# Two row tiles instead of three, rows loaded by halves of the heads, one projection of q and k for batch 0, and new orders

### What is the reference?

```python
x = L0_attn_x                                    # 32 x 256 x 128, float32
xn = layernorm(x)
out = x + attention(xn, wq, wk, wv, wo) + ffn(xn, Wg, We_gate, We_up, We_down, Ws_gate, Ws_up, Ws_down, Wsg)

# attention: 16 heads of 8, rotary embedding (RoPE) of q and k by pairs of neighbouring dims
or_ = xr * c - xi * s;  oi_ = xr * s + xi * c    # xr = x[..., 0::2], xi = x[..., 1::2]
scores = einsum('bqhd,bkhd->bhqk', xq, xk) / sqrt(8)
out = einsum('bhqk,bkhd->bqhd', softmax(scores), xv);  out = einsum('bso,ho->bsh', out, wo)

# ffn: 16 experts of 64, the top 2 by gate, and a shared expert of 256 behind a sigmoid gate
g = einsum('td,ehd->teh', xt, We_gate);  u = einsum('td,ehd->teh', xt, We_up)
y_all = einsum('teh,edh->ted', silu(g) * u, We_down)   # then the two picked, weighted
y = y + sigmoid(xt @ Wsg.T) * ((silu(xt @ Ws_gate.T) * (xt @ Ws_up.T)) @ Ws_down.T)
```

### Which lines change?

- Row tiles go from three to two; the gate tiles stay at three. The paddings of the third row tile on GpSimd go (pad.2.0 and pad.2.1). Rows of batch 2 take the tile of batch 0, rows of batch 3 that of batch 1.
- Rows are loaded by halves of the heads. A half waits for the main steps of the same half of the batch that held the tile, and scan of a half waits for that half alone. Each half has as many DMA issues as the whole had before, with half of the bytes each.
- The second, swapped projection of batch 0 goes, with its weight columns: wqk is 256 columns wide instead of 512. Batch 0 takes the shuffle as the others do, with the product by sin on VectorE.
- x of batch 1 is loaded in front of the tables (cos, sin, the weights of v and gates) instead of behind them.
- The orders of all engines are new. The number of warm products stays 44.

The diff, cut to its core:

```diff
-DEPTH = 3
+ROW_TILES = 2
+GATE_TILES = 3
...
-SWAPPED_ON_PE = (0,)
...
-                  ("wqk", 4 * D), ("wgu", CHUNKS * 2 * P), ("wo", D), ("wd", CHUNKS * D)):
+                  ("wqk", 2 * D), ("wgu", CHUNKS * 2 * P), ("wo", D), ("wd", CHUNKS * D)):
...
 PE_ORDER = """
-warm.0 warm.1 warm.2 warm.3 warm.4 warm.5 warm.6 warm.7 warm.8 warm.9 xnT.0 warm.12 warm.10 warm.13 warm.11
-warm.14 warm.15 vg.0 rope.0.0 warm.16 rope.0.1 xnT.1 warm.17 warm.18 warm.19 up.0 up.1 rope.1.0 vg.1 gates_b.0.3
-gates_b.0.0 up.2 gates_b.0.1 gates_b.0.4 up.3 xnT.2 up.4 gates_b.0.2 up.5 rope.2.0 up.6 up.7 vg.2 scan.0.0
-scan.0.1 up.8 scan.0.2 warm.20 warm.21 scan.0.3 up.9 scan.0.4 scan.0.5 down.0 down.1 scan.0.6 up.10 scan.0.7
-up.11 scan.0.8 down.2 max.0.0 down.3 down.4 scan.0.9 scan.0.10 up.12 xnT.3 scan.0.11 up.13 scan.0.12 scan.0.13
-down.5 main.0.0 main.0.1 scan.0.14 down.6 scan.0.15 main.0.2 down.7 scan.1.0 main.0.3 main.0.4 scan.1.1 up.14
...
+warm.0 warm.1 warm.2 warm.3 warm.4 warm.5 warm.6 warm.7 warm.8 warm.9 warm.12 xnT.0 warm.10 warm.13 warm.11
+warm.14 rope.0 vg.0 xnT.1 warm.15 vg.1 warm.16 warm.17 rope.1 up.0 up.1 gates_b.0.3 gates_b.0.0 warm.18
+gates_b.0.1 warm.19 up.2 xnT.2 up.3 gates_b.0.4 gates_b.0.2 warm.20 warm.21 up.4 up.5 rope.2 up.6 up.7 vg.2
+scan.0.0 up.8 scan.0.1 scan.0.2 down.0 up.9 down.1 scan.0.3 up.10 scan.0.4 down.2 scan.0.5 down.3 scan.0.6 up.11
+down.4 scan.0.7 up.12 scan.0.8 max.0.0 down.5 down.6 scan.0.9 scan.0.10 xnT.3 down.7 scan.0.11 scan.0.12 up.13
+scan.0.13 main.0.0 scan.0.14 down.8 main.0.1 scan.0.15 main.0.2 down.9 main.0.3 max.0.1 main.0.4 rope.3 main.0.5
+scan.1.0 up.14 main.0.6 up.15 main.0.7 scan.1.1 scan.1.2 pv.0.0 scan.1.3 scan.1.4 up.16 scan.1.5 main.0.8
+scan.1.6 up.17 scan.1.7 down.10 main.0.9 down.11 scan.1.8 scan.1.9 up.18 main.0.10 main.0.11 scan.1.10 up.19
+max.1.0 down.12 main.0.12 scan.1.11 main.0.13 scan.1.12 up.20 scan.1.13 main.0.14 main.0.15 scan.1.14 up.21
+scan.1.15 down.13 main.1.0 scan.2.0 main.1.1 max.1.1 pv.0.1 scan.2.1 scan.2.2 main.1.2 main.1.3 up.22 scan.2.3
+main.1.4 main.1.5 scan.2.4 down.14 scan.2.5 main.1.6 scan.2.6 vg.3 scan.2.7 main.1.7 scan.2.8 up.23 max.2.0
...
-norm.0.0 norm.0.1 xn.0 split_wqk norm.1.0 norm.1.1 rope.0.0 gating.0.0 rope.0.1 gating.0.1 parts.0.0 gating.0.2
-split.0 parts.0.2 norm.2.0 gating.0.3 norm.2.1 parts.0.4 gating.0.4 gating.0.5 gating.0.6 rope.1.0 gating.1.0
-hidden_u.0 norm.3.0 hidden_u.1 gating.1.1 hidden_u.2 hidden_u.3 gating.1.2 gating.1.3 gating.1.4 gating.1.5
-hidden_u.4 norm.3.1 gating.1.6 hidden_u.5 rope.2.0 hidden_u.6 hidden_u.7 scan.0.0 scan.0.1 scan.0.2 scan.0.3
-hidden_u.8 scan.0.4 scan.0.5 hidden_u.9 scan.0.6 scan.0.7 act.10 scan.0.8 act.11 max.0.0 hidden_u.10 hidden_u.11
...
+split.0 gating.0.3 gating.0.4 parts.0.2 gating.0.5 gating.0.6 norm.2.0 parts.0.4 norm.2.1 hidden_u.0 rope.1
+hidden_u.1 norm.3.0 hidden_u.2 gating.1.0 norm.3.1 gating.1.1 gating.1.2 hidden_u.3 gating.1.3 hidden_u.4
+hidden_u.5 rope.2 hidden_u.6 gating.1.4 scan.0.0 gating.1.5 hidden_u.7 scan.0.1 hidden_u.8 scan.0.2 gating.1.6
+hidden_u.9 scan.0.3 scan.0.4 act.10 scan.0.5 hidden_u.10 scan.0.6 scan.0.7 act.11 scan.0.8 max.0.0 hidden_u.11
...
-store_parts.0 load_rows.0 store_parts.1 load_rows.1 send_gates.1 send_shift.0.0.1 load_gates.1 send_shift.0.1.1
-store_parts.2 load_rows.2 send_shift.1.0.1 store_parts.3 send_shift.1.1.1 load_rows.3 send_shift.2.0.1
-send_gates.2 load_gates.2 send_shift.2.1.1 send_shift.3.0.1 store_out.0 send_gates.3 send_shift.3.1.1
-load_gates.3 store_out.1 store_out.2 store_out.3
+store_parts.0 load_rows.0.0 store_parts.1 load_rows.0.1 load_rows.1.0 send_gates.1 send_shift.0.0.1 load_gates.1
+send_shift.0.1.1 load_rows.1.1 store_parts.2 load_rows.2.0 send_shift.1.0.1 load_rows.2.1 store_parts.3
+send_shift.1.1.1 load_rows.3.0 send_gates.2 send_shift.2.0.1 load_gates.2 send_shift.2.1.1 load_rows.3.1
+send_gates.3 send_shift.3.0.1 store_out.0 load_gates.3 send_shift.3.1.1 store_out.1 store_out.2 store_out.3
 """
...
+
+            if b >= ROW_TILES:
+                of_half = range(half * HALF_HEADS, (half + 1) * HALF_HEADS)
+                eng.wait_ge(a_filled, max(A_INDEX["main", b - ROW_TILES, s] for s in of_half) + 1)
+
         def send_shift(eng, b, half, r):

             if r == 0:
                 eng.wait_ge(shift_high_done, HALVES * b + half + 1)
             else:
                 eng.wait_ge(v_free, V_INDEX["max", b, half] + 1)
-            if b >= DEPTH:
-                eng.wait_ge(a_filled, A_INDEX["main", b - DEPTH, H - 1] + 1)
-            to = qrows[b % DEPTH][SCAN_ROWS + r:SCAN_ROWS + r + 1, half * HALF_HEADS:(half + 1) * HALF_HEADS, :]
+            wait_rows_read(eng, b, half)
+            to = qrows[b % ROW_TILES][SCAN_ROWS + r:SCAN_ROWS + r + 1, half * HALF_HEADS:(half + 1) * HALF_HEADS, :]
             eng.dma_start(to.rearrange("r h (t c) -> r (h t) c", t=T), shift[:, half, r, :])\
                 .then_inc(shift_loaded[b][half], 16)

@@ -470,13 +478,13 @@
                     last.then_inc(a_filled, 1)
                 elif name == "rope":

-                    b, swapped = index
+                    (b,) = index
                     pe.wait_ge(xnT_done, b + 1)
                     if b == 0:
                         pe.wait_ge(wqk_split, 1)
-                    dst = v_fill("rope", b, swapped)
+                    dst = v_fill("rope", b)
                     for m in range(2):
-                        last = project(dst[:, m * S:(m + 1) * S], [w[:, 2 * m + swapped, :] for w in wqk],
+                        last = project(dst[:, m * S:(m + 1) * S], [w[:, m, :] for w in wqk],
                                        [part[:, b, :] for part in xnT])
                     last.then_inc(v_filled, 1)
...
-                        pe.wait_ge(rows_loaded[b], 16 * ROW_DMAS)
+                    if s % HALF_HEADS == 0:
+                        pe.wait_ge(rows_loaded[b][s // HALF_HEADS], 16 * ROW_DMAS)
                     dst = v_fill("scan", b, s)
...
             def split_wqk():
-                high, low = (w[:, 0:4 * D] for w in weights)
+                high, low = (w[:, 0:2 * D] for w in weights)
...
                 elif name == "rope":
-                    b, swapped = index
-                    src = filled("rope", b, swapped)[:, :].rearrange("p (m s) -> p m s", m=2)
+                    (b,) = index
+                    src = filled("rope", b)[:, :].rearrange("p (m s) -> p m s", m=2)
                     if b > 0:

                         dve.wait_ge(parts_done, b)
                     if b == 0:
                         dve.wait_ge(consts_loaded, 16)
-                    if b not in SWAPPED_ON_PE:
-
-                        v.stream_shuffle(rope_s[:, :, :].rearrange("p m s -> p (m s)"), src.rearrange("p m s -> p (m s)"),
-                                         SWAP).then_inc(swap_done, 1)
-                    term, by = ((rope_c, cos), (rope_s, sin))[swapped]
-                    v.tensor_tensor(term[:, :, :], src, by.unsqueeze(1).to_broadcast([P, 2, S]), ALU.mult)\
+
+                    v.stream_shuffle(rope_s[:, :, :].rearrange("p m s -> p (m s)"), src.rearrange("p m s -> p (m s)"),
+                                     SWAP).then_inc(swap_done, 1)
+                    v.tensor_tensor(rope_c[:, :, :], src, cos.unsqueeze(1).to_broadcast([P, 2, S]), ALU.mult)\
                         .then_inc(v_free, 1)
+                elif name == "sin":
+                    (b,) = index
...
             dma(const[:, 0:ident_end], consts[:, 0:ident_end]).then_inc(ident_loaded, 16)
             dma(const[:, wqk_at:wgu_at], consts[:, wqk_at:wgu_at]).then_inc(wqk_loaded, 16)
+            dma(xin[:, 1:2, :, :], tokens(x[1:2])).then_inc(x_second_loaded, 16)
             dma(const[:, ident_end:wqk_at], consts[:, ident_end:wqk_at]).then_inc(consts_loaded, 16)
-            dma(xin[:, 1:2, :, :], tokens(x[1:2])).then_inc(x_second_loaded, 16)
...
                 elif name == "load_rows":
-                    (b,) = index
+                    b, half = index
                     sp.wait_ge(parts_stored[b], 16)
-                    if b < DEPTH:
+                    if b < ROW_TILES:
                         sp.wait_ge(rows_padded[b], 2)
-                    else:
-
-                        sp.wait_ge(a_filled, A_INDEX["main", b - DEPTH, H - 1] + 1)
+                    wait_rows_read(sp, b, half)
                     for first, n, at, apart, each in ROW_LOADS:
-                        src = parts_dram[b, first:first + 2 * n].rearrange("(m j) (d h) c -> (j d) m (h c)", m=2, h=H)
+                        src = parts_dram[b, first:first + 2 * n]\
+                            .rearrange("(m j) (d g h) c -> g (j d) m (h c)", m=2, g=HALVES, h=HALF_HEADS)[half]
                         end = at + apart * (n * HD // each - 1) + 1
                         for i in range(each):
-                            dst = rows[b % DEPTH][at + i:end + i:apart]
```

(87 more changed lines are left out.)

30 lines of the change are left out of this document (16 added, 14 removed).

### Where does the old version spend its time?

How to read it: one execution, slowest core, us unless ns; L and a number is a source line. 1 busy time by engine, 2 the same in 40 slices (tenths; PEclk the granted TensorE clock), 3 DMA queues, 4 the chain that set the end, 5 groups by cost and what they waited for, 6 DMA issues and landing times.

```text
span 122.8 us, 3249 instructions; the slowest of 8 cores (121.8 to 122.8 us)
## 1 busy us (share of the span) xinstructions
PE 116.4 (95%) x1132; PEld 97.6 (79%) x1132; DVE 94.4 (77%) x271; ACT 77.3 (63%) x194; POOL 60.2 (49%) x76
## 2 busy tenths in 40 slices
PE   6896899999999999999999999999999999999990
...
GB/s 64 146 285 306 244 141 35 203 152 96 167 7 93 243 177 9 192 72 3 0 131 168 93 8 3 147 237 10 0 0 8 44 7 69 251 69 8 43 43 43
DMA packets 7692, 12.34 MB, mean 100 GB/s; under 512 B 1660, under 2 KB 5884, under 8 KB 6908
## 3 DMA queue, kind: packets, MB, share of 16 engines
...
q10 hardware_dynamic: 256, 0.03, 0.2%
...
HBM read 9.91 MB, written 2.15 MB: 98 GB/s over the span
## 4 chain that ended last, share of the span: by engine, by line
PE 88%; DVE 5%; DMA 2%; issue 1%; POOL 1%; ACT 1%; DVEq 0%
PE gu_bank L449 23%; PE y_bank L606 15%; PE pv_bank L550 12%; PE v_bank L523 12%; PE a_bank L513 12%; PE a_bank L502 4%; PE v_bank L449 2%; DMA xin<-x 2%; PE y_bank L458 2%; PE v_bank L579 1%; PE v_bank L562 1%; PE a_bank L490 1%; PE a_bank L469 1%; PE v_bank L532 1%; PE a_bank L570 1%
## 5 line engine op out<-in xcount | busy, mean ns | idle before, releaser
L1015 POOL TENSOR_TENSOR hidden<-hidden,gates_b 128x256 f32<-128x256 f32 x40 | 28.1, 732 | 41.8 <-DMA gates_b<-gates_dram 41.8
L720 ACT ACTIVATE probs<-a_bank 128x512 f32<-128x512 f32 x64 | 36.1, 595 | 14.8 <-PE a_bank L513 14.5
L897 DVE TENSOR_REDUCE neg_max<-v_bank 128x2 f32<-128x512 f32 x64 | 42.2, 684 | 1.4 <-PE v_bank L523 0.6
L449 PE MATMUL gu_bank<-xnT_high,weights_high 128*128 128x256 f32 x80 | 25.4, 318 | 0.5 <-DVE weights_low L422 0.5
L523 PE MATMUL v_bank<-rows 123*128 123x256 bf16 x128 | 23.3, 274 | 0.0
L449 PE MATMUL gu_bank<-xnT_low,weights_high 128*128 128x256 f32 x80 | 22.6, 282 | 0.0
L449 PE MATMUL gu_bank<-xnT_high,weights_low 128*128 128x256 f32 x80 | 22.5, 281 | 0.0
L606 PE MATMUL y_bank<-const,hidden 128*128 128x128 f32 x160 | 22.2, 274 | 0.0
L513 PE MATMUL a_bank<-rows 125*128 125x256 bf16 x128 | 21.5, 273 | 0.0
L606 PEld LDWEIGHTS y_bank<-const,hidden 128*128 128x128 f32 x160 | 20.0, 191 | 0.3
L911 DVE SCALAR_TENSOR_TENSOR act<-tanh,gu_bank 128x256 f32<-128x256 f32 x30 | 12.4, 415 | 9.0 <-ACT tanh L748 9.0
...
## 6 DMA issues: line engine op xcount, KB each, us to landing
...
```

Source lines behind the costliest of these rows:

```text
L449: last = mm(dst, w[i], x_parts[j], start=(n == 0), stop=(n == len(PASSES) - 1))
L720: act_fn(probs[:, n % PB, :, :], src[:, :].rearrange("p (t s) -> p t s", t=T), ACT.Exp, scale=SCALE).then_inc(a_free, 1)
L897: v.tensor_reduce(neg_max[:, half, at, :], src[:, :].rearrange("p (t k) -> p t k", t=T), AX_X, ALU.max, negate=True).then_inc(v_free, 1)
L1015: g.tensor_tensor(at, at, gates_b[b % DEPTH][:, min(ch, PAIRS), :], ALU.mult).then_inc(hidden_done, 1)
```

### How long did it take before?

| | |
|---|---|
| time, median of 3 runs | 125.51 us (124.67 to 126.45) |
| time of the profiled execution | 124.62 us |
| its span on the slowest core | 122.8 us (cores 121.8 to 122.8) |
| TensorE matmul busy | 116.4 us (95%), 1132 instructions |
| VectorE busy | 94.4 us (77%) |
| ScalarE busy | 77.3 us (63%) |
| GpSimd busy | 60.2 us (49%) |
| TensorE's share of the chain that ended last | 88% |
| DMA | 12.34 MB, mean 100 GB/s |

### What was predicted before the run?

TensorE was taken to bound the kernel; with the steady stretch unchanged and starting 0.5 to 1.5 us earlier, 125.5 - 0.9 = 124.6 us, 8 in 10 between 122.7 and 126.6.

### Faster or slower?

New time over old: 1.0085, so slower.

The changed kernel takes 126.34 us (median of 20 runs, 126.05 to 126.66), the kernel before 125.61 us (median of 20 runs, 124.62 to 127.58). The ratio is 1.0085, with a 95% interval of 1.0060 to 1.0109: slower, by less than 2% and clear of noise. The profiled execution took 126.18 us, its span on the slowest core is 124.4 us (cores 123.9 to 124.4). The profiled execution of the kernel before (124.62 us) is the fastest of its 20, so the two traces lie 1.6 us apart and the medians 0.7 us. The time is that of the slowest core. In the longer runs of the kernel before (27 runs beside the experiments list every core) one or two cores, not always the same, took about 1 us or more above the others; in the changed kernel all stay close together. Over all cores and runs the mean span is 122.7 us before and 124.2 us after.

What follows compares the result with a forecast made beforehand.

Steps and rivals of the forecast that it cites:

- TensorE bounds the kernel, and the change can only keep the steady stretch or open gaps in it: From 18.4 us to the last slice: TensorE at 9 tenths or more busy, its work there the same, only shuffled.
- The stretch keeps its length: From 18.4 us on: no product leaves, orders are shuffled, and the forecast takes no gain or loss there.
- adverse case: Steady stretch: in-order queue delays a shift or rows, or VectorE's longer rope delays scan banks; 2 to 3 us gaps, 127.5 us.
- Gains lie in front, the steady stretch begins 0.5 to 1.5 us earlier: Before 18.4 us: swapped projection gone and x of batch 1 sooner start the stretch earlier; 0.9 us taken off.
- hardly moves: First up product, in front: still waits for VectorE's split of the weights at 13.36 us, behind rope, sin and gating.
- 1 to 1.5 us were said: In front: batch 0's gates (16.50 us) and batch 1's transpose, following its normalisation, each about 1 to 1.5 us sooner.
- 0.73 us of TensorE leave the chain with the swapped projection: In front, batch 0: the projection's 0.73 us goes; VectorE pays with a 0.74 us shuffle besides its 0.69 us sin product.
- Waits for the two tiles stay hidden: Between main.0.7 and scan.2.0: 37 TensorE steps, an estimated 15 us, cover the wait for a freed half tile.

### Why was the prediction right or wrong?

The kernel became slower by 0.85% (ratio 1.0085), from 125.61 to 126.34 us, and the prediction had said 124.6 us, a gain of about 1 us. The measured time lies inside the range that it gave (122.7 to 126.6), but on the other side of the kernel before. **The main cause is the new interleaving of the steps behind the first scan. With the new orders kept up to the first scan and the old ones behind it the kernel took 124.95 us (ratio 0.9924, 0.9895 to 0.9953), 1.39 us less than with the new ones throughout.** The traces show how: VectorE comes late to the scan banks (the two buffers that TensorE fills with scores and VectorE empties), and TensorE, which had stood for 0.60 us between first scan and last step, stands for 3.73 us. With the new structure kept whole but the old orders, this stretch took 92.18 us, as before (92.16), where the change has 94.87. The swap changed the orders of all engines together, so that it is VectorE's which matters is read from the waits and not shown by a run of its own.

- **"TensorE bounds the kernel, and the change can only keep the steady stretch or open gaps in it": right as a frame.** The work there is the same but for 4 warm products less, and the loss is gaps.
- **"The stretch keeps its length": the step that failed.** It counted TensorE's work, saw 9 tenths in every slice, and took shuffled orders as neutral. But each scan needs one of two banks, which VectorE gives back after a maximum of 0.68 us, and in the kernel before VectorE was busy for 77% of the span, and for 14.6 of 14.9 us from 27.1 to 42 us. In the new order it does two act, two hidden, gating.2.1 and gating.2.2 and the shuffle and rope of batch 3 between the last maximum of batch 0 and the first of batch 1, and around 83 to 90 us gating, hidden, y and out between maxima of batch 3. 2.50 us of the gaps stand ahead of scan, out and wo, which take VectorE's banks; before it was 0.31 us. (The steps out and wo are the output's transpose and projection.) The prediction named VectorE's delays and "gaps of 2 to 3 us" only as its adverse case (127.5 us). The gaps were of that size, 3.1 us more than before, and the sum of the forecast had put this term at nothing.
- **"Gains lie in front, the steady stretch begins 0.5 to 1.5 us earlier": right as a start time, wrong as a gain.** The first scan starts 0.59 us earlier in the mean of the cores, with 4 warm products more ahead of it (0.45 us). In the same mean the first up product came 0.37 us later ("hardly moves"), the gates' broadcasts 1.2 us sooner (1 to 1.5 us were said), and the transpose of batch 1 1.7 us sooner (1 to 1.5 us were said). But with the old orders behind this front, 2.14 us of gaps opened ahead of the first scan of batch 1, since VectorE's first maximum wasn't ready. Part of that may be the seam between the two orders. In that kernel the mean span of all cores, 122.9 us, was no shorter than before (122.8): TensorE arrived earlier and then waited for VectorE.
- **"0.73 us of TensorE leave the chain with the swapped projection": right on price, but the projection also filled a pause.** With the new structure, the old orders and so the projection gone, TensorE paused for 1.85 us near 10 us, its granted clock fell on seven of the eight cores (to 0.50 on the slowest), and the first scan started at 28.73 us in place of 26.55; that kernel took 126.80 us. On the core that kept 1.00 it started at 27.72 us, so by this one core the lower clock is only about half of the loss, an estimate. With the new order of the front the first scan comes at 25.96 us and the clock stays at 1.00. The prediction took no account of either.
- **"Waits for the two tiles stay hidden": right in the main.** With a third tile and its paddings in GpSimd's idle time the kernel took 126.33 us (with two: 126.34 us), and by the ratios to the kernel before, 1.0040 and 1.0085, it can have gained up to half a microsecond. Between the step that frees half a tile and the scan that reads it again lay 14.9 us, where 15 us were estimated.
- **A part of VectorE's lateness is contention, which the prediction had no term for.** Three gating steps of batch 3 held instructions that took 0.59 to 0.77 us each beside GpSimd in the changed kernel, where they take 0.16 to 0.24 us alone. With these steps moved behind GpSimd's ten products the kernel took 125.83 us: 0.51 us less. That is the new place and the shorter time together.

In numbers, from the traces: 3.13 us of new gaps, less 0.45 us of warm products and 0.59 us in front, make 2.1 us up to the last step. The medians differ by 0.7 us only, because the kernel before scatters from 124.6 to 127.6 us and its profiled execution was the fastest, while the changed one keeps within 0.6 us. In the long runs of the kernel before one or two of the eight cores took about 1 to 1.9 us more than the typical one; over all cores and runs the mean span grew by 1.4 us, from 122.7 or 122.8 to 124.2. Why single cores run long stays open: in 27 runs the granted clock was 0.98 or more on every core, and it doesn't sort the long runs from the short ones. Nor was it tried which single step of the new VectorE order costs most of what is left after the gating.
